# Rotary step with ScalarE's exchange of partition blocks in place of rotated-weight products, and value products in groups of six units

**Trace summary.** The page is one execution under the profiler, slowest core; times in us unless marked ns, Lnnn a source line. Parts: engine busy times, 40 slices in busy tenths (PEclk is TensorE's granted clock), DMA queues, the critical chain, the costliest instruction groups (busy, mean ns, idle before and its releaser), DMA issues. The chain is left out here.

```text
span 3954.6 us, 117477 instructions
## 1 busy us (share of the span) xinstructions
PE 3635.4 (92%) x45824; PEld 2648.3 (67%) x45824; DVE 3031.7 (77%) x7110; ACT 2330.0 (59%) x5089; POOL 1310.0 (33%) x1898
## 2 busy tenths in 40 slices
PE   4789999999999999999999999999999999999987
PEld 3566776767676666676666777666767666667654
DVE  2678788777888777788787878777778877787753
ACT  0356666666666656666666656566666666666663
POOL 2433333333333333334333334333333333333210
PEclk9999999999999999999999999999999999999997
DMA  2343333443333343433433433343333344343332
GB/s 71 76 99 106 99 88 97 114 103 99 103 84 102 109 114 88 111 86 100 107 108 98 110 98 88 98 113 101 101 100 87 98 114 114 88 115 88 97 84 48
DMA packets 229109, 385.96 MB, mean 98 GB/s; under 512 B 120310, under 2 KB 129384, under 8 KB 228444
## 3 DMA queue, kind: packets, MB, share of 16 engines
q1 hardware_dynamic: 228700, 379.48, 36.3%
HBM read 301.58 MB, written 77.53 MB: 96 GB/s over the span
## 5 line engine op out<-in xcount | busy, mean ns | idle before, releaser
L1928 ACT ACTIVATE prob<-unit 128x400 f32<-128x400 f32 x3072 | 1429.2, 502 | 697.6 <-PE unit L1612 573.4
L2117 DVE TENSOR_REDUCE mx<-rowmax 128x1 f32<-128x481 f32 (+3 forms) x2496 | 1545.8, 648 | 148.2 <-PE rowmax L1581 140.1
L1612 PE MATMUL unit<-q_stack,k_stack 128*128 128x200 bf16 x6144 | 933.9, 255 | 106.9 <-PEq L2451 75.1
L1581 PE MATMUL rowmax<-khi,q_rows 128*128 128x481 bf16 (+3 forms) x2496 | 841.8, 374 | 86.2 <-DVE mx L2117 54.1
L1612 PEld LDWEIGHTS unit<-q_stack,k_stack 128*128 128x128 bf16 x6144 | 539.0, 100 | 454.0 <-issue 191.1
L1627 PE MATMUL pv_acc<-prob,v_aug 128*9 128x100 f32 x24576 | 683.7, 255 | 6.2 <-issue 4.2
L1627 PEld LDWEIGHTS pv_acc<-prob,v_aug 128*9 128x9 f32 x24576 | 508.3, 92 | 208.9 <-issue 125.0
L1581 PEld LDWEIGHTS rowmax<-khi,q_rows 128*128 128x128 bf16 (+1 forms) x2496 | 240.1, 101 | 290.3 <-DVE mx L2117 147.2
L2370 POOL TENSOR_TENSOR kf<-kf,khi 128x481 f32<-128x481 f32 (+1 forms) x192 | 211.8, 1103 | 376.5 <-ACT kf L1896 373.4
L2374 POOL TENSOR_TENSOR klo<-kf,kmid 128x481 bf16<-128x481 f32 (+1 forms) x192 | 211.7, 1103 | 15.4
L2398 POOL TENSOR_TENSOR kbd<-rope_a,rope_b 64x101 f32<-64x101 f32 x512 | 203.0, 396 | 40.1
(11 more groups left out here) (198 smaller groups left out, 6011.6 us busy)
## 6 DMA issues: line engine op xcount, KB each, us to landing
k_stack<-k_parts SPq DMA_DIRECT2D x1536, 90.2 KB, 3.3
ctxT<-in_ctxT SPq DMA_DIRECT2D x160, 722.0 KB, 5.4
k_parts<-khi SPq DMA_DIRECT2D x64, 361.0 KB, 2.6
k_parts<-kmid SPq DMA_DIRECT2D x64, 361.0 KB, 3.3
k_parts<-klo SPq DMA_DIRECT2D x64, 361.0 KB, 3.6
ctxN<-in_ctx_main SPq DMA_DIRECT2D x32, 704.0 KB
q_stack<-q_parts SPq DMA_DIRECT2D x768, 12.5 KB
q_stack<-mrow SPq DMA_DIRECT2D x128, 0.8 KB
```

What stands on the lines that cost most here:

```text
L1581: mm(rowmax[0:w, n % 2, 0:cw], flat[:, t * P:t * P + w], kpart[L, "hi"][:, at:at + cw], start=True, stop=True).then_inc(sem(f"max{L}_score ...
L1612: last = mm(unit[:, u % 2, i * 2 * T:(i + 1) * 2 * T], k_stack[:, p, at:at + P], qs[:, 2 * p * T:2 * (p + 1) * T], start=True, stop=True)
L1928: nc.scalar.activation(prob[u % PROBS][:], unit[:, u % 2, 0:GROUP * T], ACT.Exp, scale=scale).then_inc(sem(f"prob{L}"), 1)
L2117: v.tensor_reduce(mx[L][0:w, t, s:s + 1], rowmax[0:w, n % 2, 0:K_CUTS[s][1]], AX.X, ALU.max).then_inc(sem(f"max{L}_read"), 1)
```

**Starting point.**

| | before |
|---|---|
| median of 3 runs | 3973.16 us (3956.94 to 3977.08) |
| the profiled execution's own time | 3958.8 us |
| its span in the trace | 3954.6 us |
| PE (TensorE products) busy | 3635.4 us, 92% |
| DVE (VectorE) busy | 3031.7 us, 77% |
| ACT (ScalarE) busy | 2330.0 us, 59% |
| POOL (GpSimd) busy | 1310.0 us, 33% |
| mean granted TensorE clock | 0.961 of full speed |

**Computes.**

```python
# layer 0: 16 heads of 64; rotary positions; 16 persistent and 16 pooled memory keys; SwiGLU
q, k, v = split(rms_norm(x) @ to_qkv_w, 3)
def rope(t):
    z = t.reshape(t.shape[:-1] + (-1, 2))
    rh = stack([-z[..., 1], z[..., 0]], axis=-1).reshape(t.shape)
    return t * cos + rh * sin
q, k = rope(q), rope(k)
x = x + softmax(mask(q @ concat(k_extra, pm, k).T / 8)) @ concat(v_extra, pm, v) @ to_out_w
x = x + (silu(g) * a) @ ff_w2 + ff_b2
# layer 1: x attends to ctx, 16 heads of 8, then a layer norm
x = layer_norm(x + softmax(q1 @ k1.T / sqrt(8)) @ v1 @ Wo + bo) * gamma + beta
# layer 2: self-attention, then attention to ctx (16 heads of 8), then a gated feed-forward
# layer 3: x + softmax(x @ ctx.T) @ ctx
```

**Modification.**

- The array `w_rot` and its products are gone. The columns of `w_qkv` for q and k are reordered on the host, so that in each head of 64 the even components come first (32 partitions) and the odd ones after them (32 partitions). The cosine, sine and persistent-key constants are reordered alike.
- Two head pairs share one filling of the PSUM bank: four fillings (`qk`) of 404 columns instead of eight.
- ScalarE copies each filling to `rope_b` in four instructions of 32 partitions x 404, each reading the neighbouring block of 32 partitions. VectorE then multiplies the bank by the cosine and `rope_b` in place by the sine, 128 x 404 each.
- `PROBS` goes from 9 to 12 and `PV_UNITS` from 4 to 6.
- Nearly all numbers of `PLACES` are new. The last place of the loop on TensorE, in the table's own units, goes from 114.159 to 111.279.

```diff
-PROBS = 9
-PV_UNITS = 4
+PROBS = 12
+PV_UNITS = 6
...
 # TensorE, local
-                        for p in range(PAIRS):
-                            yield 12 + 2 * p
...
-                            bank_free(pe, "qk", p)
-                            for n, (w, at) in enumerate(((w_qkv, 0), (w_qkv, E0), (w_rot, 0), (w_rot, E0))):
-                                last = mm(bank("qk", p)[:, n * W:(n + 1) * W], w[:, at + p * P:at + (p + 1) * P], xnT[:],
-                                          start=True, stop=True)
+                        for n in range(PAIRS // 2):
+                            yield 12 + 4 * n
...
+                            bank_free(pe, "qk", n)
+                            for i in range(2):
+                                for j, at in enumerate((0, E0)):
+                                    p = 2 * n + i
+                                    last = mm(bank("qk", n)[:, (2 * i + j) * W:(2 * i + j + 1) * W],
+                                              w_qkv[:, at + p * P:at + (p + 1) * P], xnT[:], start=True, stop=True)
                             last.then_inc(sem("qk"), 1)
...
 # ScalarE, local
+                        for n in range(PAIRS // 2):
+                            yield 13 + 4 * n
+                            act.wait_ge(*nth("qk", n + 1))
+                            if n >= 2:
+                                act.wait_ge(*nth("roped", 6 * (n - 1)))
+                            for q in range(4):
+                                into, out_of = slice(32 * q, 32 * q + 32), slice(32 * (q ^ 1), 32 * (q ^ 1) + 32)
+                                last = nc.scalar.activation(rope_b[into, n % 2], bank("qk", n)[out_of, 0:4 * W].rearrange(
+                                    "p (i w) -> p i w", i=2), ACT.Copy)
+                            last.then_inc(sem("swapped"), 1)
...
 # VectorE, local
-                        for p in range(PAIRS):
-                            yield 13 + 2 * p
-                            dve.wait_ge(*nth("qk", p + 1))
-                            if p >= 2:
-                                dve.wait_ge(*nth("roped", 3 * (p - 1)))
-                            v.tensor_tensor(rope_a[:, p % 2, :], bank("qk", p)[:, 0:2 * W], cos2[:], ALU.mult)
-                            v.tensor_tensor(rope_b[:, p % 2, :], bank("qk", p)[:, 2 * W:4 * W], sin2[:], ALU.mult).then_inc(sem("qk_out"), 1)
+                        both = lambda t: t.unsqueeze(1).to_broadcast([P, 2, 2 * W])
+                        for n in range(PAIRS // 2):
+                            yield 14 + 4 * n
+                            dve.wait_ge(*nth("swapped", n + 1))
+                            v.tensor_tensor(rope_a[:, n % 2], bank("qk", n)[:, 0:4 * W].rearrange("p (i w) -> p i w", i=2),
+                                            both(cos2[:]), ALU.mult).then_inc(sem("qk_out"), 1)
+                            v.tensor_tensor(rope_b[:, n % 2], rope_b[:, n % 2], both(sin2[:]), ALU.mult).then_inc(sem("turned"), 1)
...
 # GpSimd, local
-                            yield 14 + 2 * p
-                            pool_eng.wait_ge(*nth("qk_out", p + 1))
-                            ra, rb = rope_a[:, p % 2, :], rope_b[:, p % 2, :]
+                            yield 15 + 2 * p
+                            pool_eng.wait_ge(*nth("qk_out", p // 2 + 1))
+                            pool_eng.wait_ge(*nth("turned", p // 2 + 1))
+                            ra, rb = rope_a[:, p // 2 % 2, p % 2], rope_b[:, p // 2 % 2, p % 2]
                             g.tensor_tensor(qT0[:, p, :], ra[:, 0:T], rb[:, 0:T], ALU.add).then_inc(sem("roped"), 1)
```

More of the change, by code:

```diff
@@ L82 @@
     "bank_l": [
-        ("xn", 1, "dve", "local"), ("pool_ms", 1, "dve", "local"), ("mem", 1, "dve", "local"), ("qk", PAIRS, "dve", "local"),
+        ("xn", 1, "dve", "local"), ("pool_ms", 1, "dve", "local"), ("mem", 1, "dve", "local"), ("qk", PAIRS // 2, "dve", "local"),
         ("val0", 2, "act", "local"), ("score0", 4, "dve", "local"), ("probT0", 4, "act", "local"), ("oT0", 2, "act", "local"),
@@ L130 @@
             "local": (
[L131 to L135, removed]
[3 rows of a table added]
         },
@@ L138 @@
             "local": (
-                [2, 29, 31, 34.5, 36.5, 38.5, 40.5, 41, 43, 45, 47, 49, 51, 68],
-                [6.857, 36.661, 38.938, 43.198, 44.991, 47.119, 49.185, 49.746, 51.464, 53.183, 54.901, 57.142,
-                 59.383, 70.371]),
+                [2, 13, 17, 21, 25, 29, 31, 34.5, 36.5, 38.5, 40.5, 41, 43, 45, 47, 49, 51, 68],
+                [6.857, 14.07, 18.861, 23.651, 28.442, 32.726, 35.002, 39.262, 41.056, 43.184, 45.25, 45.81, 47.529,
+                 49.247, 50.966, 53.206, 55.447, 65.899]),
         },
@@ L144 @@
             "local": (
[L145 to L149, removed]
+                [2, 4, 5, 6, 7, 9, 11, 14, 18, 22, 26, 33, 35, 36.8, 37, 38.8, 39, 40.8, 42, 58, 59, 61, 63, 65, 67,
+                 69, 71.5],
+                [2.816, 3.939, 8.431, 8.521, 9.964, 10.835, 11.728, 16.099, 20.889, 25.679, 30.47, 36.749, 38.543,
+                 39.912, 40.671, 41.956, 42.714, 43.999, 45.9, 59.794, 60.158, 61.281, 61.9, 63.314, 65.356, 66.406,
+                 68.466]),
         },
@@ L170 @@
                 [19.85, 32, 44.15, 56.3],
-                [38.352, 48.234, 56.844, 64.594]),
+                [38.352, 47.892, 56.005, 62.818]),
         },
@@ L175 @@
                 [8, 9, 45, 47, 49, 52, 54, 56],
-                [0, 0.792, 7.457, 10.188, 12.914, 16.885, 20.083, 22.137]),
+                [0, 0.792, 7.457, 10.188, 12.914, 16.885, 24.464, 28.49]),
             "local": (
[5 rows of a table removed]
[3 rows of a table added]
             "maxima1": (
@@ L194 @@
                 [0.6, 46, 48, 50, 53, 55, 57],
-                [0.488, 8.99, 11.718, 14.445, 19.157, 21.446, 23.533]),
+                [0.488, 8.99, 11.718, 14.445, 22.484, 26.434, 30.462]),
             "local": (
-                [2, 29, 31, 34.5, 36.5, 38.5, 40.5, 41, 43, 45, 47, 49, 51, 68],
-                [6.857, 35.016, 36.828, 41.088, 43.001, 45.067, 47.133, 47.693, 49.528, 51.246, 53.051, 55.373,
-                 57.291, 66.378]),
+                [2, 13, 17, 21, 25, 29, 31, 34.5, 36.5, 38.5, 40.5, 41, 43, 45, 47, 49, 51, 68],
+                [6.857, 16.645, 20.546, 24.495, 28.523, 32.468, 34.28, 38.54, 40.452, 42.518, 44.584, 45.144,
+                 47.555, 49.273, 50.992, 53.158, 54.719, 64.392]),
         },
@@ L236 @@
                 [0.2, 12, 50, 58],
-                [1.2, 3.762, 49.618, 57.418]),
+                [1.2, 3.762, 48.676, 56.476]),
             "cross1": (
@@ L242 @@
                 [19.85, 32, 44.15, 56.3],
-                [37.561, 56.818, 73.826, 82.197]),
+                [33.826, 55.876, 78.284, 82.159]),
             "stacks1": (
                 [77.7, 89.1, 100.5, 111.9],
-                [63.026, 66.626, 70.226, 74.426]),
+                [62.084, 65.684, 69.284, 72.884]),
             "keys2": (
                 [105],
-                [78.026]),
+                [76.484]),
         },
@@ L292 @@
                  45.35, 50, 66, 69, 72, 73.8, 75.6, 77.4, 78.2, 79.7, 81.2, 82.7, 87],
[5 rows of a table removed]
[5 rows of a table added]
             "prep1": (
                 [0.6, 46, 48, 50, 53, 55, 57],
[1 row of a table removed]
[1 row of a table added]
             "local": (
-                [2, 29, 31, 34.5, 36.5, 38.5, 40.5, 41, 43, 45, 47, 49, 51, 68],
-                [6.857, 33.491, 36.205, 40.597, 42.825, 46.027, 47.561, 50.099, 52.165, 53.471, 54.741, 56.845,
-                 58.406, 80.935]),
+                [2, 13, 17, 21, 25, 29, 31, 34.5, 36.5, 38.5, 40.5, 41, 43, 45, 47, 49, 51, 68],
+                [6.857, 13.804, 17.966, 21.959, 27.464, 32.64, 34.538, 42.103, 43.625, 46.516, 49.157, 49.717,
+                 52.153, 53.525, 54.901, 56.462, 58.024, 74.23]),
             "keys2": (
                 [98.7, 100.7, 102.7],
-                [26.573, 30.376, 66.022]),
+                [25.394, 30.364, 65.246]),
         },
@@ L333 @@
             "local": (
-                [3, 5.5, 8, 14, 16, 18, 20, 22, 24, 26, 28, 33.8, 35.8, 37.2, 37.8, 39.2, 39.8, 41.2, 42.5, 60],
-                [3.299, 8.626, 10.31, 17.858, 19.266, 20.674, 22.174, 26.483, 27.89, 29.298, 31.309, 39.474, 41.702,
-                 43.086, 44.372, 45.405, 46.438, 47.54, 49.074, 62.195]),
[3 rows of a table added]
             "prep1": (
                 [13, 47, 49, 51],
-                [4.599, 12.052, 14.957, 23.582]),
[1 row of a table added]
             "cross1": (
                 [58, 61],
-                [56.434, 58.659]),
[1 row of a table added]
             "keys2": (
                 [99.5, 101.5, 103.5],
-                [63.026, 65.931, 68.833]),
[1 row of a table added]
         },
@@ L349 @@
         "sync": {
+            "local": (
+                [0],
+                [0]),
             "prep1": (
                 [0.2, 12, 50, 58],
-                [0, 23.83, 45.341, 52.541]),
-            "local": (
```

(155 more changed lines are left out.)

**Outcome.** Faster: a run takes 2.9% less time than it did.

The kernel after takes 3852.93 us in the median (3849.69 to 3855.29, 4 runs), the kernel before 3971.35 us (3956.94 to 3977.08, 4 runs). The ratio is 0.9707, with a 95% interval of 0.9679 to 0.9734: 118 us faster (106 to 127 us by the interval).

What follows compares the result with a forecast made beforehand. TensorE was taken to bound the kernel, busy for 92% of the span. Removed products (113 us) and fewer value entries (26 us) gave 139 us, less 34 us given back: 3973 - 105 = 3868 us, range 3815 to 3935 us.

Steps and rivals of the forecast that it cites:

- TensorE's work bounds the kernel, and less of it is the gain: TensorE, busy for 92% of the span: removing the `w_rot` products shortens passes nearly by their own length, 113 us.
- An entry into the value products costs 0.1 us, 26 us in all: Value products on TensorE: 8 groups per attention instead of 12, so 8 fewer entries per sequence, saving 26 us.
- A quarter of the gain, 34 us, is given back through ScalarE's bursts, a longer rotary chain and remaining waits: Deduction from the 139 us gain for ScalarE's copies, the longer one-bank chain and TensorE's waits: 139 - 34 = 105 us.
- VectorE should lose a little time with fewer, larger multiplications: VectorE's rotary multiplications: fewer, larger instructions lose a little time, and VectorE does not bound; no size given.
- The way to the other side, bursts that stall TensorE, about 4090 us: ScalarE's four copy bursts per sequence each stall TensorE 2 us: 256 us against 139 us gained; slower had chance 0.10.
- The rival: The way to a slower kernel: ScalarE's bursts stall TensorE for 256 us, about 4090 us; slower had chance 0.10.

**Why the prediction held, and which of its terms did not.**

The forecast was 3868 us with a range of 3815 to 3935 us and 0.82 for faster; the kernel takes 3852.93 us against 3971.35 us before.

- **TensorE's work bounds the kernel, and less of it is the gain: right.** This is the main cause. The span fell by 101.4 us and TensorE's busy time by 98.1 us. With each remaining rotary product issued twice in the new kernel, so that the old number was back, it took 3967.11 us, as long as the kernel before (ratio 1.0023, 1.001 to 1.0036). The removed products are worth 114 us by the medians (125 us by the two ratios to the kernel before, 106 us by the spans of the two profiled executions); the forecast, from the distance between two starts in the timeline, was 113 us. Their busy time would have misled: the 160.2 us of the group count the overlapped ends of its records.
- **An entry into the value products costs 0.1 us, 26 us in all: too small in TensorE's own time.** The forecast counted the delay in front of a group alone. From its start to the next product's start, a group of 32 records held TensorE for 0.81 us at full clock (at 2152.78 us in the kernel before), one of 48 for 1.15 us (at 1055.56 us in the kernel after): three of the one cost 0.12 us more than two of the other. With the delay in front (0.30 us to the next start instead of some 0.2 us), an estimate from these starts is 0.2 us for each of 256 entries, some 50 us. The group's busy time fell by less, from 683.7 to 642.9 us. How much of this reached the kernel's time was not isolated: the one run with groups of four had its places interpolated and took 4079.75 us.
- **A quarter of the gain, 34 us, is given back through ScalarE's bursts, a longer rotary chain and remaining waits: the size came out by luck, the make-up did not.** The quarter was a guess. With one copy of 128 partitions in place of the four of 32, which leaves out the exchange, the new kernel was 28 us faster, so the bursts and their work on ScalarE cost about that. But larger terms, which the forecast did not have, stand against one another. The new order took TensorE's waits for the row maxima from 66.4 to 11.7 us in a stretch of 3000 us. New waits around the seam of the passes added 55 us in that stretch. And the mean clock fell from 0.961 to 0.933: 547 records of the scores `unit` ran at the lower level instead of 277, each with 0.19 us to the next start instead of 0.10 us, which is an estimate of 25 us for that group and goes with its busy time, 29 us up. For all of TensorE the estimate is 44 us, half of the 88.8 us by which its busy time at the lower level grew. (The row-maximum products, 27 us up in busy time, are no sign of it: their mean record went from 374 to 376 ns, and 58 instead of 48 ran at the lower level.) Everything in the change but the products summed to 7 us slower, where the forecast had 26 - 34 = 8 us slower; that terms of this size cancelled so nearly is luck.
- **VectorE should lose a little time with fewer, larger multiplications: right for them, wrong for the engine.** The rotary multiplications fell from 184.7 to 173.8 us, though the one by the sine is now held up by GpSimd in places (below). With the rotary step alone in the old order, VectorE was busy for 3020.4 us against 3031.7 us before. In the new order it rose to 3067.3 us: three groups that have nothing to do with the rotary step (`xs_final`, `xs_cross`, and the sum of `junk_cross` and `x_kept`) took 41 us more, since the new places put them beside GpSimd instructions. It did not bound: TensorE's waits for VectorE's maxima shrank.
- **The way to the other side, bursts that stall TensorE, about 4090 us: the direction is what the old order shows, the size is met by chance.** The rotary step alone, with the old places, nine buffers and groups of four, its new steps put at fixed distances behind TensorE's, took 4081.42 us. TensorE's waits for ScalarE's results were 142 us in 3000 us instead of 20.8 us. With one copy in place of four that kernel took 3928.79 us. The same copies thus cost 153 us in the old order and 28 us in the new. The rival had 256 us for them; in the old order some 80 us came from elsewhere (places, the longer chain, larger fillings), which no run separates.
- **The order was taken as given in the forecast, and it decides the sign.** The new rotary step was 3.0% slower than the kernel before in the old order, with those fixed distances, and 2.9% faster with new places, twelve buffers and groups of six. Which of these three does how much of the 228 us between the two is open; the old places with groups of six were not run.

The clock's own cost stays open as well. A try to hold it up with value products moved to the end of the pass left it at 0.932 and cost 36 us; they ran at 1.2 GHz between TensorE's last dependent step and the barrier, and the busy time of the value products rose by 28.2 us. All recorded executions on the new places show mean clocks of 0.925 to 0.940, all on the old ones 0.946 to 0.961, so it goes with the places; by how much it slows the kernel no run says, and the 44 us above are an estimate of work time alone.

**What to carry to other kernels.**

When one engine is busy for 92% of the span, price removed work by the distance between starts on that engine, not by the duration of a record or the busy time of its group, and then check that the idle time stays the same. Work moved to another engine that executes in order must be looked at as bursts: ask what stands in its queue behind each burst and who waits for it. With a fixed order over all engines, test a new step only together with an order made for it: here the same step was 3.0% slower in the old order, and a group size changed with interpolated places cost 227 us.

**What the hardware showed that was not expected.**

- **ScalarE's copy costs its columns, not its partitions.** 32 x 404 took 498 ns, 128 x 404 took 508 ns, so that the exchange in four blocks costs almost four times one copy. The Trainium skill, page "ScalarE: Activation LUTs", section "Step-by-step: what each stage is for", gives one element per cycle and lane for every function; the two durations agree with a rate per lane.
- **VectorE stops while GpSimd holds SBUF, once both of its inputs lie there.** In the kernel before the sine product (202 columns) read PSUM and never took over 360 ns, whether GpSimd ran or not. In the kernel after (404 columns, both inputs in SBUF) its median is 570 ns and its mean 789 ns:

```profile
L2216 DVE TENSOR_TENSOR rope_b<-bank_l,sin 128x202 f32<-128x202 f32 x256 | 91.4, 357 | 0.0
```

```profile
L2216 DVE TENSOR_TENSOR rope_b<-rope_b,sin 128x404 f32<-128x404 f32 x128 | 101.0, 789 | 0.0
```

  Of its 128 instructions 60 started while a GpSimd instruction ran: they took 1044 ns in the mean, at most 1398 ns. The others took at most 570 ns. The cosine product, as large and with one input in PSUM, never took over 580 ns, though 36 of its 128 started while GpSimd ran. One case:

```profile
1188.51 1.11 POOL L2370 TENSOR_TENSOR kf<-kf,khi 128x481 f32<-128x481 f32 x1 [7.78 <-ACT kf L1885]
1188.66 1.40 DVE L2216 TENSOR_TENSOR rope_b<-rope_b,sin 128x404 f32<-128x404 f32 x1
```

  VectorE's product started at 1188.66 us and ended 0.44 us after GpSimd's, which ended at 1189.62 us. The Trainium skill, page "SBUF — State Buffer", section "SBUF: two separate sides", says that an exclusive lock is held for the whole instruction when VectorE has two SBUF inputs and GpSimd reads SBUF too; this trace agrees. Other instructions were held in the same way: 28 of the 32 of `xs_final` (100 x 128, from `x` and a column of `stat_final`) started during GpSimd's `kf` and took 974 ns, ending 0.08 us after it, where the other four took 344 ns. In the kernel before none of them met a GpSimd instruction, and the group took 10.8 us instead of 28.7 us. So the order also decides which instructions of VectorE stand still.
- **The clock fell while TensorE was busy.** In the kernel before it dropped at 942 to 944 us with TensorE busy for all of the 2 us, and in the kernel after at 1035 to 1037 us likewise. Both times TensorE was in the sixteen 8-column products at the end of a pass, whose records show it busy and move few columns; in the timeline of the kernel before:

```profile
940.67 3.25 PE L1781 MATMUL bank_c<-vs,probT 100*100 100x8 f32 x32
```
